# Decoder layer on one core: GpSimd's sum of x1 and bias before both scatters, ScalarE's reciprocal deviations one slot earlier

**Profiler page.** How to read it: one execution, slowest core, us unless ns; L and a number is a source line. 1 busy time by engine, 2 the same in 40 slices (tenths; PEclk the granted TensorE clock), 3 DMA queues, 4 the chain that set the end, 5 groups by cost and what they waited for, 6 DMA issues and landing times.

```text
span 486.3 us, 13729 instructions
## 1 busy us (share of the span) xinstructions
PE 431.5 (89%) x4508; PEld 298.3 (61%) x4508; DVE 355.5 (73%) x1236; ACT 296.7 (61%) x951; POOL 202.1 (42%) x247
## 2 busy tenths in 40 slices
PE   4759899998998998998998988678799999999993
PEld 3424455655655555655655546556688888888782
DVE  5474567787878878778778776788477777777594
ACT  1125578877777886877868775663155555555530
POOL 7702003012235244252312324576066666666481
PEclk9999999999999999999999998858899999999997
DMA  7700101001102102002011101712233333332294
GB/s 193 187 24 1 48 2 35 26 14 51 33 7 79 31 14 85 19 26 74 25 52 41 38 19 40 236 50 79 50 96 93 92 95 93 95 91 67 87 333 132
DMA packets 41604, 34.69 MB, mean 71 GB/s; under 512 B 6464, under 2 KB 36432, under 8 KB 41536
## 3 DMA queue, kind: packets, MB, share of 16 engines
q1 hardware_dynamic: 36478, 24.51, 17.9%
q0 software_dynamic: 4320, 8.99, 5.5%
q10 hardware_dynamic: 738, 0.33, 0.3%
HBM read 17.26 MB, written 12.09 MB: 60 GB/s over the span
## 4 chain that ended last, share of the span: by engine, by line
PE 60%; DVE 21%; issue 8%; ACT 8%; SPq 1%; DMA 1%; POOL 1%; DVEq 0%; ACTq 0%; POOLq 0%
PE ps_scores L855 10%; PE ps_shared L872 6%; ACT probs L949 6%; PE ps_shared L723 5%; PE ps_scores L677 5%; PE ps_scores L706 5%; DVE negmax L1157 4%; PE ps_scores L809 4%; PE ps_shared L863 3%; PE ps_shared L660 3%; PE ps_scores L702 2%; PE ps_scores L711 2%; DVE res L1211 2%; PE ps_shared L823 2%; PE ps_scores L847 2%
## 5 line engine op out<-in xcount | busy, mean ns | idle before, releaser
L610 POOL DMA_INDIRECT ys<-ctx_t,xload x71 | 69.2, 975 | 46.7 <-ACT ctx_t L1044 44.2
L949 ACT ACTIVATE probs<-ps_scores 128x512 f32<-128x512 f32 x128 | 73.4, 612 | 10.8 <-PE ps_scores L711 10.8
L591 POOL DMA_INDIRECT xs<-xrow,posu x64 | 65.1, 1018 | 26.5 <-issue 13.4
L597 POOL TENSOR_TENSOR x1b<-x,bias 128x128 f32<-128x128 f32 x32 | 14.6, 455 | 140.2 <-DVE x L1178 140.1
L855 PE MATMUL ps_scores<-wide,xe 128*128 x213 | 68.2, 430 | 0.0
L1157 DVE TENSOR_REDUCE negmax<-ps_scores 128x4 f32<-128x512 f32 x64 | 42.8, 676 | 17.4 <-PE ps_scores L684 17.3
L945 ACT ACTIVATE s_copy<-ps_scores 128x512 f32<-128x512 f32 x64 | 37.5, 598 | 27.3 <-PE ps_scores L684 27.3
L1362 DVE COPY probs<-ps_shared 128x256 f32<-128x256 f32 x71 | 30.1, 425 | 23.4 <-PE ps_shared L863 23.4
L872 PE MATMUL ps_shared<-wd,probs 128*128 x284 | 43.4, 275 | 0.1
L677 PE MATMUL ps_scores<-wide,qk 32*128 32x512 f32 x256 | 38.4, 670 | 5.7 <-ACT probs L949 4.4
L1157 DVE TENSOR_REDUCE negmax<-s_copy 128x4 f32<-128x512 f32 x64 | 42.8, 676 | 0.0
(11 more groups left out here) (219 smaller groups left out, 1040.1 us busy)
## 6 DMA issues: line engine op xcount, KB each, us to landing
xload<-xs SPq DMA_DIRECT2D x71, 66.0 KB, 1.9
wide<-qk SPq DMA_DIRECT2D x64, 64.0 KB, 1.9
wide<-ys SPq DMA_DIRECT2D x8, 512.0 KB, 8.4
ctx_t<-in_ctx SPq DMA_DIRECT2D x32, 64.0 KB, 2.0
out_x<-res SPq DMA_DIRECT2D x8, 256.0 KB, 3.1
ys<-ctx_t,xload POOLq DMA_INDIRECT x71, 2.4
wd<-in_L_ffn_w_down SPq DMA_DIRECT2D x8, 128.0 KB, 3.4
xs<-xrow,posu POOLq DMA_INDIRECT x64, 2.4
```

Source lines behind the costliest of these rows:

```text
L591: pool.indirect_dma_start(out=xs, out_offset=bass.IndirectOffsetOnAxis(ap=posu[:, g % 2, k, u:u + 1], axis=0), in_=xrow[:, g % 2, k, u, :] ...
L610: pool.indirect_dma_start(out=ys, out_offset=bass.IndirectOffsetOnAxis(ap=xload_i[:, i % XL, C + 1:C + 2], axis=0), in_=ybuf[:, i % 4, :], ...
L949: act.activation(probs[:, b % 2, j * HJ:(j + 1) * HJ, :].rearrange("p a t -> p (a t)"), SC[score_bank(("scores_t", b), j)][:], ACT.Exp)\
```

**Timings so far.**

- time, median of 3 runs: 490.0 us (489.73 to 490.85)
- the profiled execution: 488.43 us, its span 486.3 us
- PE busy: 431.5 us (89%)
- DVE busy: 355.5 us (73%)
- ACT busy: 296.7 us (61%)
- POOL busy: 202.1 us (42%)
- chain that ended last: PE 60%, DVE 21%, issue 8%, ACT 8%, SPq 1%, DMA 1%, POOL 1%

**Computes.**

```python
x = x + attn(layernorm(x), W_attn, b_attn, W_proj, b_proj)
x = x + xattn(ctx_1024, ctx_1024, layernorm(x), Wk, Wv, bv, Wq, bq, Wo, bo)
x = x + ffn(layernorm(x), router_w, w_gate, w_up, w_down, sw_gate, sw_up, sw_down, gate_w)

def layernorm(x, eps=1e-05):
    m = mean(x, axis=-1); v = var(x, axis=-1)
    return (x - m) / sqrt(v + eps)
# ffn: the two best experts of each token, weighted by softmax, plus sigmoid(gate) * shared expert
```

**Change tried.** Two entries move. On GpSimd, `scatter` of part 0 goes from the first place of a slot to the place behind `attn_out`, so that the sum of x1 and bias stands ahead of both scatters of the slot and `norm_x` stands between them. On ScalarE, `rstd_x` is done for sequence s + 3 in place of s + 2, so that a group's reciprocal deviations are computed one ScalarE slot earlier. No instruction is added or taken away.

```diff
     "POOL": [
-        ("scatter", -3, 0, None),
         ("weights", -24, None, None),
         ("attn_out", 6, None, None),
+        ("scatter", -3, 0, None),
         ("norm_x", 16, None, 0),
         ("scatter", -3, 1, None),
     ],
@@
     "ACT": [
-        ("rstd_x", 2, None, 0),
+        ("rstd_x", 3, None, 0),
         ("turn_x2", -8, None, None),
```

**Predicted.** The prediction took the attention stage's chain through TensorE, VectorE and ScalarE as the bound; six moved groups at 0.45 us minus 0.45 absorbed summed to 0, giving 490.0 us, no change, range 489.0 to 491.0.

**After the run.** The kernel now needs 0.9% more time.

The changed kernel took 495.35 us (median of 10 runs, 492.77 to 496.52) against 490.45 us of the kernel before in the same comparison (489.61 to 491.9). The ratio is 1.009, with a 95% interval from 1.0069 to 1.0111: 3.4 to 5.4 us slower.

A forecast was written before the change was run, and what follows sets the result against it.

The forecast's parts named there:

- The chain runs through TensorE, VectorE and ScalarE, and GpSimd holds about 1% of it: Attention stage: the chain ending last runs through TensorE, VectorE and ScalarE; GpSimd holds about 1% and spends the stage waiting.
- Normalising can start 3 to 4 us earlier, and nobody needs it earlier: GpSimd's normalising of a group: some 3 to 4 us earlier, unneeded, since TensorE took one group up 18.7 us later.
- No work is added or removed: Whole change, acting in the attention stage: it adds and removes no work; no size in us was given.
- In an ordinary slot the sum and two scatters keep their moments: GpSimd, ordinary slot: sum still waits for x1, so it and two scatters keep their moments; scatters' indices half a slot later.
- ScalarE's pair is taken in by 0.48 us of idle time: ScalarE's Ln and Exp, 0.45 us, a slot earlier: absorbed by 0.48 us idle before copying yu; six groups, sum 0.
- The rival that was named: ScalarE's pair not absorbed, the copies behind it holding up TensorE: 6 x 0.45 = 2.7 us more, 492.7 us; slower: 0.18.

**Why the forecast of no change was wrong.**

The main cause: GpSimd's normalising, moved forward by both halves of the change together, came to lie over two VectorE tensor_scalar instructions, which then had to wait for it. The first (L1195, rows for the experts) grew from 0.34 to 1.86 us, the second (L1188, rows for cross attention) from 0.34 to 1.21 us, and the slot by 1.3 us, in three groups of eight. With the whole change in place and GpSimd held until the old moment of normalising, the time was 490.64 us against 490.46 before (ratio 1.0011, 0.9987 to 1.0034), where the change without that hold had a ratio of 1.009. The first instruction's wait is the one that cost: with it removed (GpSimd's first tensor instruction made ready about 0.6 us later) the second still took about 0.92 us, and the attention pipeline from L1188's first run to its 29th took 237.62 us, against 237.42 before and 241.48 with the change.

Point by point:

- "The chain runs through TensorE, VectorE and ScalarE, and GpSimd holds about 1% of it": right for the kernel before, and misleading. In the slot concerned that chain ran through TensorE, and after the change through the two VectorE instructions: an engine off the chain lengthened instructions beside it until they were on it, with no semaphore between them. The engines of this kernel are made to meet only at semaphores, but here they also met in time. No wait names GpSimd; the loss shows as VectorE's busy time, 355.5 to 364.0 us.
- "Normalising can start 3 to 4 us earlier, and nobody needs it earlier": right about the moment (from 4.79 us behind the start of L1195 to 0.71) and about the consumer (after the change 24 us passed between the end of the multiplication by the deviations, 142.46 us, and TensorE's transposes, 166.50), and this was the step that failed. It put a price of zero on moved work because nothing waited for it; it cost 1.3 us in each of three slots. The forecast says nothing of what else ran at the new moment: in the trace of before, VectorE's two tensor_scalar instructions stood at 172.10 and 174.17 us, right where GpSimd would be from about 172 to 176.
- "No work is added or removed": right in instructions, wrong as a statement on busy time.
- "In an ordinary slot the sum and two scatters keep their moments": right. In a slot without normalising the first scatter began 0.61 us behind the start of the sum before and 0.60 after, the second 1.90 in both. With GpSimd's list alone changed the time was 490.45 against 490.46 us.
- "ScalarE's pair is taken in by 0.48 us of idle time": right. The copy behind it followed with no gap and no delay, and with ScalarE's list alone changed the time was 490.99 against 490.46 us (ratio 1.0007, 0.9984 to 1.0029). The rival that was named, 2.7 us from this pair at 492.7 us, was the wrong one; that it too pointed to a slower kernel was luck.

Each half alone costs nothing that can be measured, and the two together 0.9%. With GpSimd's list alone, normalising still waits for the deviations and comes after both VectorE instructions. With ScalarE's list alone it starts right behind the sum, so that VectorE's first instruction meets only the rest of GpSimd's first (0.63 us in place of 0.34) and the second takes 1.02 us; the 0.72 us that VectorE idled in that slot before, and the slack behind it, take in nearly all, and the slot grows by less than 0.1 us. With both, a scatter stands ahead of normalising, and the first instruction waits through the scatter and the whole of GpSimd's first tensor instruction. Then the lost 2.39 us (1.52 + 0.87) exceed what the slot can take in.

The waiting belongs to the form of the instruction. VectorE's product with the rotary factors, which reads PSUM and runs between the two, took at most 0.75 us before and after, beside GpSimd's tensor instruction too. With the same two instructions given a row sum to put out, they took 0.40 us, the first while a tensor instruction was ready behind the scatter, the second beside one that ran.

The Trainium skill, page "SBUF — State Buffer", section "Who interferes with whom", says that VectorE shares a pair of SBUF ports with GpSimd, that copies, casts and tensor_scalar, though not the tensor_scalar that also writes out its accumulator, can run in a mode that takes both of VectorE's port pairs, and that whoever comes second then waits for the whole instruction of the other. The trace agrees in that both instructions end within 0.1 us behind GpSimd's (at 1.86 and 1.21 us), and in the 0.40 us with the accumulator; the mode itself stands in no row. It differs in that the first VectorE instruction began 0.71 us ahead of the recorded start of the GpSimd instruction that it waited for. Read beside the list of what VectorE runs in that slot, this rule would have named the collision beforehand, but not its price, for with ScalarE's half alone the two collide as well and the kernel took the time of before.

What the explanation covers: 4.06 us in the stretch of the attention pipeline from L1188's first run to its 29th, within the interval of the whole loss (3.4 to 5.4 us). The spans of the two profiled executions differ by 7.9 us. About 1.9 us of that lie at the start, before the collisions: VectorE's first L1188 began at 56.54 us before and 58.42 after, but at 56.07 to 57.58 us in variants that took the time of before, so at least a part of this is scatter between executions. About 2 us lie behind the stretch: from L1188's 29th run to the end 192.3 us pass before and 194.3 after, but 192.9 to 196.4 in variants that took the time of before, so this is within that scatter.

**What to carry to other kernels.**

Before moving work on GpSimd to a moment where "nobody waits for it", list what VectorE runs at that moment: here a tensor_scalar from SBUF to SBUF waited for GpSimd, while a product that reads PSUM, at the same moment, did not, so a place beside such an instruction is the one to try. Compare an engine's busy time and the longest case of each line (for L1195 0.34 us in median, 1.87 at most) before looking for waits: this collision left no wait on the engine that suffered it. Two reorderings that are each free can cost together, so a pair is to be timed as a pair.

**What was not expected of the hardware.**

A GpSimd tensor instruction that was ready behind an indirect DMA held VectorE off before its own recorded start. VectorE's tensor_scalar L1195 began 0.71 us ahead of it, during the scatter, and took 1.86 us; with the tensor instruction made ready only about 0.6 us later, and begun at the same moment of the slot, it took 0.34 us, in one execution and in every slot of it. Indirect DMAs alone left L1195 at 0.34 to 0.36 us; L1188, VectorE's other tensor_scalar, took 0.49 to 0.59 us in some slots where it began beside the second of two scatters, and inside the stretch those slots did not grow. At which point GpSimd's instruction begins to hold VectorE off, and why L1188 is held beside some scatters and L1195 beside none, was not tried.
